# Group norm and attention: the turned maxima taken first in VectorE's round, and a reordered prologue

**Profiler page.** How to read it: one execution, slowest core, us unless ns; L and a number is a source line. 1 busy time by engine, 2 the same in 40 slices (tenths; PEclk the granted TensorE clock), 3 DMA queues, 4 the chain that set the end, 5 groups by cost and what they waited for, 6 DMA issues and landing times.

```text
span 3405.2 us, 86257 instructions
## 1 busy us (share of the span) xinstructions
PE 3316.6 (97%) x37040; PEld 1776.8 (52%) x37040; DVE 2628.2 (77%) x2277; ACT 2453.5 (72%) x2761; POOL 1527.5 (45%) x1019
## 2 busy tenths in 40 slices
PE   5999999999999999999999999999999999999998
PEld 2455555555555555555555555555555555555554
DVE  6878778787787877878778787877878778787775
ACT  2777777777777777777777777777777777777776
POOL 2443535336363453635436254353533636345452
PEclk9999999999999999999999999999999999999999
DMA  2222332232322413213223132233223232241221
GB/s 93 66 54 73 79 81 61 60 84 68 88 62 53 109 45 85 77 40 107 63 72 82 51 88 62 74 79 77 65 60 84 67 88 62 53 109 46 60 77 49
DMA packets 249790, 242.87 MB, mean 71 GB/s; under 512 B 159296, under 2 KB 159296, under 8 KB 249408
## 3 DMA queue, kind: packets, MB, share of 16 engines
q1 hardware_dynamic: 249408, 237.36, 27.1%
HBM read 69.22 MB, written 33.55 MB: 30 GB/s over the span
## 4 chain that ended last, share of the span: by engine, by line
PE 93%; ACT 2%; issue 2%; DVE 1%; DMA 0%; POOL 0%; SPq 0%; ACTq 0%; DVEq 0%; POOLq 0%
PE sc L880 13%; PE sc L881 12%; PE proj L788 12%; PE proj L790 12%; PE proj L789 12%; PE o_acc L896 8%; PE side L859 8%; PE o_acc L904 7%; PE o_acc L898 7%; ACT p L514 1%; ACT ph L521 1%; PE sc L788 1%; PE sc L790 1%; PE sc L789 1%; ACT vh L498 1%
## 5 line engine op out<-in xcount | busy, mean ns | idle before, releaser
L514 ACT ACTIVATE p<-sc 128x1024 f32<-128x1024 f32 x1024 | 1047.9, 1023 | 836.2 <-PE sc L881 823.9
L378 POOL TENSOR_TENSOR pl<-p,ph 128x1024 f16<-128x1024 f32 x252 | 538.7, 2138 | 1571.3 <-ACT ph L521 1434.8
L645 DVE TENSOR_REDUCE max_all<-side 128x2 f32<-128x2048 f32 x512 | 1169.6, 2284 | 67.8 <-PE side L859 67.6
L521 ACT ACTIVATE ph<-p 128x1024 f16<-128x1024 f32 x1024 | 1082.4, 1057 | 24.4
L662 DVE TENSOR_TENSOR pl<-p,ph 128x1024 f16<-128x1024 f32 x772 | 1022.3, 1324 | 19.8 <-ACT ph L521 19.8
L880 PE MATMUL sc<-q_cross,k_cross 128*128 128x512 f16 x2048 | 777.4, 380 | 15.5 <-ACT p L514 13.9
L881 PE MATMUL sc<-q_main,k_main 65*128 65x512 f16 x2048 | 779.2, 380 | 0.0
L896 PEld LDWEIGHTS o_acc<-vh,ph 128*128 128x128 f16 x8192 | 542.8, 98 | 277.0 <-issue 211.6
L896 PE MATMUL o_acc<-vh,ph 128*128 128x65 f16 x8192 | 634.0, 194 | 0.5 <-ACT ph L521 0.5
L898 PE MATMUL o_acc<-vl,ph 128*128 128x64 f16 x8192 | 628.5, 193 | 0.0
L898 PEld LDWEIGHTS o_acc<-vl,ph 128*128 128x128 f16 x8192 | 531.2, 98 | 62.7
(11 more groups left out here) (107 smaller groups left out, 3379.2 us busy)
## 6 DMA issues: line engine op xcount, KB each, us to landing
x_sb<-x SPq DMA_DIRECT2D x64, 512.0 KB, 5.6
stage<-x SPq DMA_DIRECT2D x120, 256.0 KB, 5.0
y<-stage SPq DMA_DIRECT2D x120, 256.0 KB, 2.0
q_cross<-nat_h SPq DMA_DIRECT2D x128, 128.0 KB, 2.3
q_cross<-nat_l SPq DMA_DIRECT2D x128, 128.0 KB, 2.3
k_cross<-nat_l SPq DMA_DIRECT2D x128, 128.0 KB, 2.4
k_cross<-nat_h SPq DMA_DIRECT2D x128, 128.0 KB, 2.3
q_main<-nat_h SPq DMA_DIRECT2D x128, 128.0 KB, 2.4
```

The source lines that it names most:

```text
L514: nc.scalar.activation(p32[:, s % 2, :, :], sc[:, :, :], ACT.Exp, scale=1.0 / MS).then_inc(exp_done, 1)
L521: nc.scalar.activation(ph[:, s % RING, :, :], p32[:, s % 2, :, :], ACT.Copy).then_inc(ph_done, 1)
L645: nc.vector.tensor_reduce(max_all[:, :, n], side[:, :, :, :].rearrange("p h k t -> p h (k t)"), axis=AX.X, op=ALU.max).then_inc(max_reduce ...
```

**Old kernel.**

| what | before |
|---|---|
| median of three runs | 3408.35 us |
| profiled execution, its time | 3406.94 us |
| profiled execution, its span | 3405.2 us |
| TensorE (PE) matmul busy | 3316.6 us, 97% |
| VectorE (DVE) busy | 2628.2 us, 77% |
| ScalarE (ACT) busy | 2453.5 us, 72% |
| GpSimd (POOL) busy | 1527.5 us, 45% |
| mean granted TensorE clock | 0.999 |
| first projection matmul of 512 columns begins | 39.72 us |
| the second half of that first product begins | 42.23 us |

**Reference program.**

```python
xn  = group_norm(x.reshape(16, 512, 1024))            # 32 groups, gamma and beta per channel
qkv = einsum('oc,bct->bot', w_qkv, xn) + b_qkv        # w_qkv is 1536 x 512
w   = softmax(einsum('bct,bcs->bts', q * s, k * s))   # 16 * 8 heads, 1024 x 1024 each
h   = einsum('bts,bcs->bct', w, v)
out = xn + einsum('oc,bct->bot', w_proj, h) + b_proj
```

**Modification.** In VectorE's round 7 `max_finish` and the copy of the group mean (`gn_mean`, split off from `gn_center`) stand ahead of `tile_low`; `gn_var` too stands ahead of it in round 0 of the second phase. In the prologue the x transfers are issued first; raw weights have four buffers (`ph` and `pl` are borrowed too) and are loaded and split in three parts, q/k first, then v, then the output projection. The first image is normalised by ScalarE (block 0) and VectorE (blocks 1 to 3), VectorE takes its low parts and forms scale and shift; GpSimd keeps the power function and gets the fill of `k_main`. The sums of the value bias move from ahead of the first projection tile to behind the sixth.

```diff
@@ raw_w
-            flat = (stage[...] if c % 2 else p32[...])
-            return flat[:, 0:3 * C], flat[:, 3 * C:4 * C]
+            flat = (p32[...], stage[...], ph[...].bitcast(f32), pl[...].bitcast(f32))[c]
+            return flat[:, 0:2 * C], flat[:, 2 * C:3 * C], flat[:, 3 * C:4 * C]
@@ sync
+            for c in range(CT):
+                sp.dma_start(x_sb[:, c, :], x_v[0, :, c, :]).then_inc(x_loaded[c], 16)
+            for c in range(2):
+                sp.dma_start(raw_w(c)[0], wqkv_v[:, c, 0:2 * C]).then_inc(wqk_loaded[c], 16)
             ... (bias_raw, bproj_raw, gam, bet)
+            for c in range(2, CT):
+                sp.dma_start(raw_w(c)[0], wqkv_v[:, c, 0:2 * C]).then_inc(wqk_loaded[c], 16)
             for c in range(CT):
-                sp.dma_start(x_sb[:, c, :], x_v[0, :, c, :]).then_inc(x_loaded[c], 16)
-            for c in range(CT):
-                if c >= 2:
-                    sp.wait_ge(w_split_l, 2 * (c - 1))
-                sp.dma_start(raw_w(c)[0], wqkv_v[:, c, :]).then_inc(w_loaded[c % 2], 16)
-                sp.dma_start(raw_w(c)[1], wproj_v[:, c, :]).then_inc(w_loaded[c % 2], 16)
+                sp.dma_start(raw_w(c)[1], wqkv_v[:, c, 2 * C:3 * C]).then_inc(wvp_loaded[c], 16)
+                sp.dma_start(raw_w(c)[2], wproj_v[:, c, :]).then_inc(wvp_loaded[c], 16)
@@ gpsimd, prologue
+            nc.gpsimd.memset(k_main[D:D + 1, :, :, :], MS).then_inc(rows_ready, 1)
...
-            affine_form(0)
-            for c in range(CT):
-                normalise(c)
-            for c in range(CT):
-                low_normalised(0, c)
+            pool.wait_ge(var_eps_done, 1)
+            nc.gpsimd.tensor_tensor(rstd[:, :], var_eps[:, :], minus_half[:, :], ALU.pow).then_inc(affine, 1)
@@ scalar, prologue
             for c in range(CT):
-                act.wait_ge(w_loaded[c % 2], 32 * (c // 2 + 1))
-                nc.scalar.activation(wq_h[:, c, :], raw_w(c)[0], ACT.Copy, scale=WS).then_inc(w_split_h, 1)
-                nc.scalar.activation(wp_h[:, c, :], raw_w(c)[1], ACT.Copy, scale=WS).then_inc(w_split_h, 1)
+                wqk_high(c)
+            act.wait_ge(affine, 4)
+            nc.scalar.activation(x_sb[:, 0, :], x_sb[:, 0, :], ACT.Identity, bias=gn_shift[:, 0:1],
+                                 scale=gn_scale[:, 0:1]).then_inc(xn_done[0], 1)
+            for c in range(CT):
                 high_normalised(0, c)
+            for c in range(CT):
+                wv_high(c)
             act.wait_ge(bias_ready, 1)
             for n in range(2 * QK):
                 qk_high(n // QK, n // QK, n % QK, sc[:, n % 2, :])
+                if n < CT:
+                    wp_high(n)
@@ vector, every phase
                 for r in range(KT):
+                    if r == KT - 1 and has_next:
+                        max_finish(g + 1, start=False)
+                    if norm and r == KT - 1:
+                        gn_mean(b + 1)
+                    if p == 1 and r == 0 and not last:
+                        gn_var(b + 1)
                     if r > 0:
                         tile_low(b, p, r - 1, vpar, first, last)
...
-                    if r == KT - 1 and has_next:
-                        max_finish(g + 1, start=False)
                     if norm and r == KT - 1:
                         gn_center(b + 1)
-                    if p == 1 and r == 0 and not last:
-                        gn_var(b + 1)
@@ vector, prologue
             gn_aggregate(0)
+            wqk_low(0)
+            gn_mean(0)
             gn_center(0)
+            wqk_low(1)
             gn_var(0)
+            wqk_low(2)
+            first_affine()
+            dve.wait_ge(affine, 4)
+            for c in range(1, CT):
+                nc.vector.tensor_scalar(x_sb[:, c, :], x_sb[:, c, :], gn_scale[:, c:c + 1], gn_shift[:, c:c + 1],
+                                        ALU.mult, ALU.add).then_inc(xn_done[c], 1)
+            wqk_low(3)
             for c in range(CT):
-                ... (low part of all weights of block c)
+                first_low(c)
+            for c in range(CT):
+                wv_low(c)
             for k in range(2 * KT):
...
+                if 0 < k <= CT:
+                    wp_low(k - 1)
+                if k == 6:
+                    ... (bproj from the bias sums)
@@ tensor, prologue
-            pe.wait_ge(w_split_l, 2 * CT)
-            ... (bias sums)
             for k in range(2 * KT):
                 for part in range(2):
                     if k == 0:
-                        pe.wait_ge(xl_done, 2 * part + 2)
+                        pe.wait_ge(wqk_lo, 2 * part + 2)
+                        pe.wait_ge(xl_done[2 * part], 1)
+                        pe.wait_ge(xl_done[2 * part + 1], 1)
+                    if k == 2 * QK:
+                        pe.wait_ge(wv_lo, CT)
...
+                    if k == 5 and part == 1:
+                        sum_value_bias()
```

More of the change, by code:

```diff
@@ L131, in attention_block_kernel @@
         o_acc = pb("o_acc", [P, HALF], f32)
-        w_loaded = [sem(f"w_loaded{i}") for i in range(2)]
+        wqk_loaded = [sem(f"wqk_loaded{c}") for c in range(CT)]
+        wvp_loaded = [sem(f"wvp_loaded{c}") for c in range(CT)]
         small_loaded = sem("small_loaded")
@@ L136, in attention_block_kernel @@
         x_again = [sem(f"x_again{j}") for j in range(CT)]
-        w_split_h = sem("w_split_h")
-        w_split_l = sem("w_split_l")
+        wqk_hi, wqk_lo = sem("wqk_hi"), sem("wqk_lo")
+        wv_hi, wv_lo = sem("wv_hi"), sem("wv_lo")
+        wp_hi, wp_lo = sem("wp_hi"), sem("wp_lo")
         consts_ready = sem("consts_ready")
@@ L157, in attention_block_kernel @@
         res_ready = sem("res_ready")
-        xn_done = sem("xn_done")
-        xh_done = sem("xh_done")
-        xl_done = sem("xl_done")
+        xn_done = [sem(f"xn_done{c}") for c in range(CT)]
+        xh_done = [sem(f"xh_done{c}") for c in range(CT)]
+        xl_done = [sem(f"xl_done{c}") for c in range(CT)]
         resid_done = sem("resid_done")
@@ L225, in raw_w @@
         def raw_w(c):
-            flat = (stage[:, :, :].rearrange("p a t -> p (a t)") if c % 2 else
-                    p32[:, :, :, :].rearrange("p s h t -> p (s h t)"))
-            return flat[:, 0:3 * C], flat[:, 3 * C:4 * C]
+            flat = (p32[:, :, :, :].rearrange("p s h t -> p (s h t)"), stage[:, :, :].rearrange("p a t -> p (a t)"),
+                    ph[:, :, :, :].rearrange("p s h t -> p (s h t)").bitcast(f32),
+                    pl[:, :, :, :].rearrange("p s h t -> p (s h t)").bitcast(f32))[c]
+            return flat[:, 0:2 * C], flat[:, 2 * C:3 * C], flat[:, 3 * C:4 * C]
         def by_head(t):
@@ L248, in _ @@
             sp.dma_start(bet[:, :], beta).then_inc(small_loaded, 16)
+            for c in range(2, CT):
+                sp.dma_start(raw_w(c)[0], wqkv_v[:, c, 0:2 * C]).then_inc(wqk_loaded[c], 16)
             for c in range(CT):
-                sp.dma_start(x_sb[:, c, :], x_v[0, :, c, :]).then_inc(x_loaded[c], 16)
-            for c in range(CT):
-                if c >= 2:
-                    sp.wait_ge(w_split_l, 2 * (c - 1))
-                sp.dma_start(raw_w(c)[0], wqkv_v[:, c, :]).then_inc(w_loaded[c % 2], 16)
-                sp.dma_start(raw_w(c)[1], wproj_v[:, c, :]).then_inc(w_loaded[c % 2], 16)
-            sp.wait_ge(w_split_l, 2 * CT)
+                sp.dma_start(raw_w(c)[1], wqkv_v[:, c, 2 * C:3 * C]).then_inc(wvp_loaded[c], 16)
+                sp.dma_start(raw_w(c)[2], wproj_v[:, c, :]).then_inc(wvp_loaded[c], 16)
+            sp.wait_ge(wv_lo, CT)
+            sp.wait_ge(wp_lo, CT)
             for j in range(CT):
@@ L301, in phase @@
                     for c in range(CT):
-                        sp.wait_ge(xl_done, CT * b + c + 1)
+                        sp.wait_ge(xl_done[c], b + 1)
                         sp.dma_start(x_sb[:, c, :], x_v[ahead, :, c, :]).then_inc(x_loaded[c], 16)
@@ L368, in _ @@
             nc.gpsimd.memset(minus_half[:, :], -0.5).then_inc(consts_ready, 1)
+            pool.wait_ge(consts_ready, 6)
+            nc.gpsimd.memset(k_main[D:D + 1, :, :, :], MS).then_inc(rows_ready, 1)
+            pool.wait_ge(rows_ready, 2)
             pool.wait_ge(small_loaded, 64)
-            pool.wait_ge(consts_ready, 6)
             def low_numerators(g, s):
@@ L406, in normalise @@
                 nc.gpsimd.tensor_scalar(x_sb[:, c, :], x_sb[:, c, :], gn_scale[:, c:c + 1], gn_shift[:, c:c + 1],
-                                        ALU.mult, ALU.add).then_inc(xn_done, 1)
+                                        ALU.mult, ALU.add).then_inc(xn_done[c], 1)
             def low_normalised(nb, c):
-                pool.wait_ge(xn_done, CT * nb + c + 1)
-                pool.wait_ge(xh_done, CT * nb + c + 1)
-                nc.gpsimd.tensor_tensor(xl[:, c, :], x_sb[:, c, :], xh[:, c, :], ALU.subtract).then_inc(xl_done, 1)
+                pool.wait_ge(xn_done[c], nb + 1)
+                pool.wait_ge(xh_done[c], nb + 1)
```

(89 more changed lines are left out.)

**Effect.** Change in run time: -1.3%.

The changed kernel takes 3365.15 us (median of four runs, 3362.36 to 3365.92), the kernel before 3408.17 us in the same comparison. The ratio is 0.9873 with a 95% interval of 0.9861 to 0.9885: 43.0 us less time.

What follows compares the result with a forecast made beforehand. Outside the first 40 us the kernel was taken as bound by TensorE, busy 97%, so only its idle time could be won. Phases and prologue summed as 3408.35 - 24.8 - 14.4 = 3369 us, range 3359 to 3380.

Steps and rivals of the forecast that it cites:

- the mechanism in the phases: VectorE's rounds: scaling the turned maxima before the q/k or v tile's low part removes TensorE's whole wait, -24.8 us.
- the low part would hardly move: VectorE's rounds with a q/k or v tile: the low part itself waits for ScalarE's high part; no size given.
- the 24.8 us of listed idle time: Phases: TensorE's waits before the maxima pass, 0.82 us in the stretch shown, 24.8 us over the kernel, all to go.
- 14.4 us forecast: Prologue: first product's last input at 26.5 us against 42.2 us, less 1.3 us of bias sums: -14.4 us.
- The last low part of x: Prologue: last input of the first product, at 16.0 + 4.0 + 1.2 + 5.3 = 26.5 us by VectorE's own order.
- The earlier x transfers: Prologue: they move the power function, begun at 15.37 for 1.04 us, about 1.9 us forward, to end near 14.5.
- The weight split that was forecast behind the power function: Prologue, VectorE: after the power function, about 1.5 us of weight split and affine form before the normalisations.
- The normalisations: Prologue, VectorE: three normalisations at 1.32 us each, estimated from another subtraction, 4.0 us in the sum.
- The low parts: Prologue, VectorE: four low parts at 1.32 us each, estimated from another subtraction, 5.3 us in the sum.
- the bias sums: Prologue: 1.3 us of value bias sums move behind the first product's last input, taking 1.3 us off the gain.
- The reason given for the old prologue: Old prologue: TensorE waited until 38.41 us for the last low weights, late because channels 2 and 3 reused buffers.
- The way to a slower kernel: 63 rounds: VectorE held at the turn, late low parts cost TensorE 1.0 us each, 3432 us; slower by over 0.2%: 0.01.

**Why the prediction was right, and which steps of it were off.**

The time of 3369 us was forecast, with 3359 to 3380 as the range; 3365.15 us was measured. Where the kernel was won was foreseen; the mechanism in the phases was right and its size short, and in the prologue errors of both signs nearly cancelled, which was luck. (Below, "the seventh tile" is the moment at which ScalarE reads the seventh q/k tile of the prologue, 59.38 us before and 46.49 after; from there on both prologues take the same time. The slow and the fast pace of TensorE are starts of 512-column matmuls 0.43 and 0.22 us apart.)

**The main cause: TensorE no longer waits for the scaled maxima.** TensorE is the engine that the phases wait for (97% busy before, 99% after). VectorE scaled the maxima only after a low part that itself waited for ScalarE, though it had been idle for that time. With the new order in the phases alone, on the old prologue, the kernel took 3378.33 us against 3407.67: 29.3 of the 43.0 us. The prediction had this mechanism, and that the low part would hardly move; it starts 0.03 us after the high part that it needs.

**The step that was mis-sized: it took the 24.8 us of listed idle time for all that the wait cost.** The cost is 29.5 us between the two traces and 29.3 by the run with this part alone. The idle column counts from the end of the matmul before, and that end overlaps with the next start: in a third phase of an image the last score matmul starts at 439.03 and has 0.38 us, the wait is listed as 0.82, yet the next product starts 1.20 us after it where the changed kernel has 0.31, so 0.89 us were lost. In the second phase of an image the two were 0.46 us apart instead of 0.31; half of that 0.15 us wait hides within the modelled duration, the other half is too short to be listed. Thirty waits of 0.89 or 0.90 and sixteen of 0.15 are 29 us, and the distances of all 63 turns add up to 29.4 us less. The Trainium skill says in Perfetto Trace Analysis, "Tensor Engine Instruction (MATMUL, LD_WEIGHTS)", that the profiler reports an end of a matmul that is estimated from its size and not observed. The traces agree: matmuls with a duration of 0.38 us start 0.22 us apart.

**The prologue: 14.4 us forecast, 12.9 us at the seventh tile.** The last low part of x was forecast at 26.5 us and ended at 26.63. That is an error of 3.6 us and others of 0.9 and 2.5 us the other way:

- The earlier x transfers were to bring the end of the power function from 16.4 to 14.5 us. It ended at 18.07. VectorE's statistics were ready 2.2 us earlier, at 10.2 us, but its bias operations stood ahead of the aggregation and waited until 12.2 us for small loads that were now issued behind x and the first weights (2.2 us against the forecast). Two weight splits of VectorE, now ahead of the variance, added 0.6 us, and the power function took 1.85 us instead of 1.04 (0.8 us), beside a VectorE split that had begun before it. With only the bias operations moved behind the variance the seventh tile was read at 44.47 us instead of 46.49: 2.0 us given back.
- The weight split that was forecast behind the power function ran beside it, so that scale and shift were ready 0.6 us after its end and not 1.5: 0.9 us less.
- The normalisations were taken at 1.32 us each, from a subtraction with two inputs; they took 0.75. The low parts took 1.16 us instead of 1.32. With the split between them (1.13 us instead of 1.2) these are 2.5 us less.

**The slow first matmuls were left out.** The second half of the first product started at 27.02 us and not at the 26.5 forecast, behind a first half at 0.43 us a matmul, and ran at that pace itself, whereas before TensorE was fast from 42.56 us on, after seven matmuls and 1.3 us of small bias sums ahead of them; whether the sums helped no run tells, since without them the count was seven in one run too. 42.23 - 27.02 = 15.2 us of lead became 14.1 at the first tile that ScalarE reads (43.90 and 29.81), and 12.9 after the bias sums, which cost 1.2 us at their new place (1.3 forecast). With eight extra matmuls on the idle TensorE from 21.2 us on the pace was fast from 25.80 us, and the seventh tile was read 1.5 us earlier.

**The reason given for the old prologue was only part of it.** The prediction had it that TensorE started late because channels 2 and 3 were loaded into reused buffers. In the kernel before that load does stand in the chain (issued at 27.32 us, used by ScalarE from 32.04), but so does GpSimd's work on x: GpSimd needed 2.4 us for a low part that takes VectorE 1.16, and while it ran VectorE's split of 512 columns took 2.60 us instead of 0.69, twice in that chain. In the changed kernel it is GpSimd that weighs more: with x given back to it, and four buffers kept, the seventh tile came 7.5 us later and the kernel took 3372.61 us; with the q/k weights put back into two buffers it came 1.5 us later (the last low part of x came 2.5 us later, and seven slow matmuls instead of twelve made up for 1.0 us). There the first product no longer waits for the v and output weights, so the 1.5 us are not what the reuse cost in the old order, and that, like the worth of the four buffers of the v and output weights, was not measured. The forecast number was near only since it was added up from the new kernel's own order on VectorE, which does not ask why the old one was late.

**The way to a slower kernel** that was named, VectorE held at the turn and low parts late in 63 phases, did not come: TensorE's other waits are what they were (13.9 us for ScalarE's exponentials before, 13.8 after).

**What to carry to other kernels.**

When an engine takes several results in a fixed order, put first the one that is ready first, above all when the engine that sets the time waits for it: here swapping two instructions of 0.27 and 0.7 us, the second of which had to wait anyway, gave 29 us. Read the cost of a wait on TensorE from the distance of starts, with the wait and without it, and not from the idle column alone. When transfers or work are put forward, look at everything that is put behind them in the same queue and at what stands in program order before the consumer: the 2.2 us won by early x loads were lost to a wait for four small vectors. And compare moments inside the traces before totals when the matter is 1 or 2 us: here single executions of one kernel lay up to 3.6 us apart.

**What the runs showed of the hardware.**

- Two engines in the same memory: VectorE's split of 512 columns took 0.68 us alone, 0.69 us beside GpSimd's small operations on 128 x 4 values and 2.60 us beside its subtraction of 128 x 1024, in the kernel before and in the run that gave x back to GpSimd. In the other direction GpSimd's power function on 128 x 4 values lasted 1.85 us when a VectorE split had begun 0.26 us before it (changed kernel, 15.96 and 16.22 us), and 1.05 us when the split began 0.21 us after it (bias operations moved, 14.94 and 14.73 us) or when none ran (q/k weights in two buffers, 16.63 us). The Trainium skill says in SBUF — State Buffer, "SBUF: two separate sides", that an operation of VectorE with two SBUF inputs and one of GpSimd that reads SBUF lock each other out of a shared port pair for the whole instruction. These durations agree with it; no run here took the port itself apart.
- TensorE's pace after idleness: in the changed kernel, after 9.0 us without work, twelve matmuls of 512 columns came 0.43 us apart, the pace of 1.2 GHz, from 24.51 to 29.5 us; with the q/k weights in two buffers seven (27.05 to 29.9), with the new prologue alone ten (24.45 to 28.7). The clock column of the profile reads 1.00 in these first stretches, so that the clock is read here from the distance of starts. The Trainium skill says in TensorE: Matmul & The Clock Gate, "Part 1: The HAM clock gate (the "warmup" mystery)", that the count of slow matmuls varies from run to run. The ten and the twelve, of two kernels with the same prologue, agree with it.
- TensorE's clock fell again in the phases of the first image. The first line is a window of the changed kernel (us of TensorE, its weight loads, VectorE, ScalarE and GpSimd busy, then the granted clock), the others are the timeline of its end:

```profile
118.25:121.60 3.35, 3.31 (x31) 1.75 (x31) 3.25 (x6) 2.08 (x2) 2.19 (x3) 0.50 0.13 30
...
120.80 0.62 PE L946 MATMUL sc<-q_cross,k_cross 128*128 128x512 f16 x1
121.22 0.60 PE L947 MATMUL sc<-q_main,k_main 65*128 65x512 f16 x1
121.64 0.39 PE L946 MATMUL sc<-q_cross,k_cross 128*128 128x512 f16 x1
121.87 0.38 PE L947 MATMUL sc<-q_main,k_main 65*128 65x512 f16 x1
```

  It was 0.50 once more from 166.0 to 169.4 us. TensorE had been busy 6.28 of the 8.20 us before the first fall (110.0 to 118.2) and 7.55 of the 11.00 us before the second (155.0 to 166.0), with no idle time longer than 1.5 and 1.8 us; the runs in which the clock did not fall there have the same waits. The kernel before has two such stretches (from 131.2 and 179.0 us), the new prologue alone one (from 117.5), the one with extra matmuls one (from 165.8), the one with the q/k weights in two buffers none. The run with none needed 1.1 us less than the changed kernel from the seventh tile to the end, and the missing second fall of the new prologue alone was worth 1.2 us. Why it fell in one execution and not in another no run here tells.
